# TensorE multiplies the identity by itself, 512 columns at a time, in its waits between the modulated queries and the routing

### What does this kernel compute?

```python
# end of _L1_conv_ref
modulator = jnp.clip(context_all @ w_mod + b_mod, -100.0, 100.0)
out = query * modulator @ w_proj + b_proj
# _L2_attn_ref, on the layer-normed tokens
proj = jnp.tanh(jnp.einsum('btd,ad->bta', x, Wp) + bp)
g = jax.nn.sigmoid(jnp.einsum('bta,oa->bto', proj, Wg))
return _windowed_sum(g * x, 16) / _windowed_sum(g, 16)
# _L2_ffn_ref, on the layer-normed tokens
logits = jnp.einsum('bsd,de->bse', x, gate_w) + gate_b
top_probs, top_idx = jax.lax.top_k(softmax(logits), 2)
dispatch = sum(one_hot(top_idx) * top_probs / sum(top_probs))
hidden = silu(x @ w1[e]) * (x @ w2[e])       # for each of 16 experts
return sum over e of dispatch[e] * (hidden @ w3[e])
```

### Which lines change?

A helper, `keep_busy`, is added to TensorE's program: it multiplies the identity (128 x 128) by itself repeated four times, 512 columns, into a bank that nothing reads before it is started anew, and signals nobody. It is called at six places; counted over the loops that is 18 products: one after each of the first three `qm_ready`, two after the projection, one before each of the first three `y_ready` waits, one after each `numer_done`, two after the first variance of the second norm, and one at the head of each of the four `logits`.

```diff
+            def keep_busy(bank, n=1):
+
+                for _ in range(n):
+                    mm(PS[bank][:, :], ident, K["ident"].unsqueeze(1).to_broadcast([P, 4, P]), start=True, stop=True)
+
@@
+            for k in range(1, NK):
+                pe.wait_ge(S("qm_ready"), k)
+                keep_busy(k - 1)
             pe.wait_ge(S("qm_ready"), NK)
             for b in range(B):
                 ins = mm(out_b(b), cols(qmC, b, P), K["proj"], start=False, stop=(b % 4 == 3))
                 if b % 4 == 3:
                     ins.then_inc(S("proj_ps"), 1)
 
+            keep_busy(3, 2)
             for k in range(NK + 2):
                 if k < NK:
+                    if k < 3:
+                        keep_busy(3)
                     pe.wait_ge(S("y_ready"), k + 1)
@@
-            pe.wait_ge(S("numer_done"), 4)
+            for n in range(4):
+                pe.wait_ge(S("numer_done"), n + 1)
+                keep_busy(6)
+            pe.wait_ge(S("ln_var"), NK + 1)
+            keep_busy(6, 2)
 
             pe.wait_ge(S("gate_split"), 1)
 
             def logits(quarter):
+                keep_busy(6)
                 h, r = quarter // 2, quarter % 2
```

### What did one profiled run look like?

The page is one execution under the profiler, slowest core; times in us unless marked ns, Lnnn a source line. Parts: engine busy times, 40 slices in busy tenths (PEclk is TensorE's granted clock), DMA queues, the critical chain, the costliest instruction groups (busy, mean ns, idle before and its releaser), DMA issues.

```text
span 560.4 us, 7722 instructions
## 1 busy us (share of the span) xinstructions
PE 481.0 (86%) x2209; PEld 373.8 (67%) x2209; DVE 391.0 (70%) x650; ACT 304.4 (54%) x550; POOL 295.5 (53%) x220
## 2 busy tenths in 40 slices
PE   5886999955748979999999999997779967998985
PEld 3752899733538846787788877875679866455553
DVE  3143227558485759898988989889776685878683
ACT  3113122302514268777877778776457755767672
POOL 2102596403113029898988989889550022566563
PEclk9698999996765599999999999999579979899998
DMA  7992400230000068553544535420000000000000
GB/s 262 426 259 49 82 0 2 54 41 0 0 0 1 3 241 290 175 213 150 220 154 164 211 150 222 152 75 0 1 0 1 1 1 0 0 20 9 19 9 19
DMA packets 18516, 51.50 MB, mean 92 GB/s; under 512 B 4416, under 2 KB 13248, under 8 KB 14016
## 3 DMA queue, kind: packets, MB, share of 16 engines
q1 hardware_dynamic: 18208, 50.20, 27.0%
q10 hardware_dynamic: 288, 1.05, 0.5%
HBM read 47.31 MB, written 1.31 MB: 87 GB/s over the span
## 4 chain that ended last, share of the span: by engine, by line
issue 29%; PE 28%; DVE 16%; POOL 16%; ACT 4%; DMA 4%; POOLq 1%; SPq 1%; DVEq 1%; ACTq 0%
PE ps L430 9%; POOL relwl L1470 6%; POOL hidl L1426 6%; DVE hid L1244 4%; POOL small L1412 3%; PE ps L515 2%; PE ps L633 2%; PE ps L500 2%; DVE xc L1098 1%; DVE small L1104 1%; PE ps L624 1%; DVE xc L1111 1%; DVE small L1096 1%; ACT hidh L883 1%; DMA dsp<-dsp_rows 1%
## 5 line engine op out<-in xcount | busy, mean ns | idle before, releaser
L1426 POOL TENSOR_TENSOR hidl<-hid,hidh 128x512 fp32r<-128x512 f32 x128 | 166.2, 1301 | 49.5 <-ACT hidh L883 41.2
L1237 DVE TENSOR_TENSOR prod<-dsp,ps 128x512 f32<-128x512 f32 x128 | 88.0, 687 | 23.5 <-PE ps L535 8.9
L883 ACT ACTIVATE hidh<-hid 128x512 fp32r<-128x512 f32 x128 | 80.9, 633 | 42.0 <-DVE hid L1244 41.5
L1244 DVE TENSOR_TENSOR hid<-prod,ps 128x512 f32<-128x512 f32 x128 | 86.9, 680 | 0.0
L1412 POOL TENSOR_TENSOR small<-small 128x8 f32<-128x8 f32 x16 | 29.6, 1849 | 101.9 <-DVE small L1106 101.9
L865 ACT ACTIVATE ps<-ps 128x512 f32<-128x512 f32 x128 | 74.3, 581 | 0.0
L1470 POOL TENSOR_TENSOR relwl<-relw,relwh 128x512 fp32r<-128x512 f32 x32 | 46.8, 1461 | 40.0 <-DVE relwh L1359 40.0
L561 PE MATMUL ps<-hidh,W3hl 128*128 128x512 f32 x128 | 51.3, 401 | 4.1 <-POOL hidl L1426 1.7
L530 PE MATMUL ps<-yS,W1h 128*128 (+1 forms) x128 | 52.1, 407 | 1.3 <-ACT dT L877 0.7
L534 PE MATMUL ps<-yS,W2h 128*128 (+1 forms) x128 | 50.4, 394 | 0.6 <-DVE prod L1237 0.6
L561 PE MATMUL ps<-hidl,W3hl 128*128 128x512 f32 x128 | 50.4, 394 | 0.0
(11 more groups left out here) (235 smaller groups left out, 945.2 us busy)
## 6 DMA issues: line engine op xcount, KB each, us to landing
dsp<-dsp_rows SPq DMA_DIRECT2D x31, 1024.0 KB, 4.7
band_w<-in_band SPq DMA_DIRECT2D x1, 3584.0 KB, 20.6
band_w<-in_band SPq DMA_DIRECT2D x1, 2560.0 KB, 12.5
band_w<-in_band SPq DMA_DIRECT2D x1, 1536.0 KB, 6.9
late<-in_late SPq DMA_DIRECT2D x1, 1209.5 KB, 25.2
xR<-in_x ACTq DMA_DIRECT2D x2, 512.0 KB, 5.2
w1raw<-in_L_ffn_w SPq DMA_DIRECT2D x2, 512.0 KB, 27.8
w2raw<-in_L_ffn_w SPq DMA_DIRECT2D x2, 512.0 KB, 12.4
```

The lines of the kernel that those rows point to most:

```text
L883: act.activation(hidh[e % 4][:, :], hid[e % 4][:, :], ACT.Copy).then_inc(S("hidh_sb"), 1)
L1237: TT(prod[e % 2][:, :], dsp[e // 4][:, e % 4, :], PS[2 + e % 2][:, :], ALU.mult).then_inc(S("prod_sb"), 1)
L1244: TT(hid[e % 4][:, :], prod[e % 2][:, :], PS[4 + e % 2][:, :], ALU.mult).then_inc(S("hid_sb"), 1)
L1426: TT(hidl[e % 4][:, :], hid[e % 4][:, :], hidh[e % 4][:, :].bitcast(F32), ALU.subtract).then_inc(S("hidl_sb"), 1)
```

### What were the times without the change?

| | before |
|---|---|
| time, median of 3 runs | 564.38 us (563.21 to 565.21) |
| time of the profiled execution | 562.2 us |
| span in its profile | 560.4 us |
| granted TensorE clock, mean over the span | 0.901 |
| TensorE matmul busy | 481.0 us (86%) |
| VectorE busy | 391.0 us (70%) |
| GpSimd busy | 295.5 us (53%) |

### What happened to the run time?

Run time went down by 1.5%.

The changed kernel takes 554.88 us (median of 6 runs, 554.60 to 557.62), the kernel before 563.56 us on the same occasions (6 runs, 563.21 to 565.21). The ratio is 0.9849, 95% interval 0.9827 to 0.9871: 8.7 us or 1.5% faster.

A forecast was written before the change was run, and what follows sets the result against it. From the logits on, TensorE at the lower clock was taken to bound the kernel. Logits 6.5 us earlier, dispatch turns perhaps 1, first norm 0.5 to 1: about 8 us, 564.4 to 556.5 us, range 552 to 564.5.

The forecast's parts named there:

- The path: From the logits on, TensorE sets the path: last quarter split at 178.4 us, turned only at 182.2, logits end 191.5.
- The level of the clock: After 160 us the clock stayed at 0.50 on busy 16-column matmuls; wider work brought it back (pair 1.97 to 1.07 us).
- The price of a filler: Each added 512-column f32 product on TensorE takes 0.9 us at full clock, 1.7 at half.
- The logits' sum: Second turn to logits' end: 20.2 us at half clock becomes 10.1, plus 3.6 for four products; ends near 185.0, 6.5 earlier.
- The turns behind the logits and the first norm: Dispatch turns at full clock gain perhaps 1 us; the first norm's turns and projections another 0.5 to 1.
- The window matmuls: No filler stands in the waits from 147 to 154 us, so nothing is expected from them.
- Fillers in waits cost nothing: 14 of the 18 added products sit in waits and should cost almost nothing.
- The rival: Wait after first turn or narrow logits drop the clock despite fillers; four cost 6.8 us, 571 us; chance of slower 0.14.
- the expert loop keeps its length: Behind the logits, routing on VectorE, row transfers and expert loop keep their length and just start earlier.

### Why was the prediction right?

The main cause of the 8.7 us is that TensorE made the transposes and the logits ahead of the routing at a granted clock of 1.00 instead of 0.50. From the second turn (eight transposes) to the end of the logits the kernel took 20.22 us before and 14.03 after, 6.2 us, although four of the added products (fillers), of 0.87 us each, had been put into that stretch. Which fillers do it was shown by leaving them out: with the eight around the projection and the first norm alone the kernel took 562.46 us (562.92 before) and that stretch 20.23 us; with the ten later ones alone (six in the waits behind the window matmuls, four in the logits) 556.36 us and 14.02.

- **The path.** The prediction said that TensorE, not the norm before it, sets the time from the logits on. It did: VectorE sat idle 6.6 us for the logits before, 0.4 us after.
- **The level of the clock.** The prediction read from one row, TensorE busy 10 us of 10 at 0.50, that matmuls of 16 columns do not bring the clock back, and from a pair of wide ones that those do. The row also holds eight transposes of 128 columns, so what it shows is that the two kinds of narrow work together do not. With that said both hold, and more: such work also loses the clock. With the four fillers in the logits taken out, the clock stood at 1.00 until 179 us and then fell to 0.50, with TensorE busy without a gap since 177.5, and the kernel took 561.20 us.
- **The price of a filler.** Forecast 0.9 us at full clock, 1.7 at half. The chain of the kernel after has 0.86 for each that lies on it, and the one that ran at half clock, in the kernel with the four in the logits alone, took 1.71 us.
- **The logits' sum.** Halving 20.2 us and adding 3.6 gave an end near 185.0 us, 6.5 earlier; the end came at 184.69, of which 0.6 was gained earlier and 6.2 here. The stretch took 14.03 us where the sum had 13.7. TensorE waits nowhere in it; the pieces take slightly more than half at the full clock, start to start 0.93 us for a turn that took 1.76 and 1.90 us for sixteen narrow matmuls that took 3.63.
- **The turns behind the logits and the first norm.** Forecast about 1 us and 0.5 to 1. From the end of the logits to VectorE's second dispatch product (an expert's values times their routing weights) it was 10.82 us before, 9.83 after and 10.91 with only the early eight, so 1.0; from the modulator matmuls to the first window matmul 37.70 us before and 37.17 after, so 0.5. The window matmuls, where no filler stands, gained nothing, as said: first window matmul to second turn 17.42 and 17.41 us.
- **Fillers in waits cost nothing.** The two right before the first turn end as its data comes: the split that this turn waits for ended 0.14 us ahead of it with the fillers and 0.15 us without.
- **The rival.** The clock was to fall in the wait after the first turn or among the narrow matmuls in spite of the fillers, and the four on the path to cost 1.7 us each, for 571 us. Half of its condition is real: the clock does fall among the narrow matmuls when nothing wide stands between them. Its price is not. With the four in the logits alone, begun at 0.50, only the first took 1.71 us; the clock was back at 1.00 by 178 us, behind that filler, a bias product of 256 columns and narrow matmuls, and the kernel took 559.40 us, still faster than before.

One term the prediction did not have. It said that the expert loop keeps its length and only starts earlier. In the profiled execution after, the clock fell at 193 us and the loop's first matmuls ran at half. TensorE's timeline after:

```profile
196.45 0.63 PE L551 MATMUL ps<-yS,W2l 128*128 128x512 f32 x1
...
201.31 0.39 PE L551 MATMUL ps<-yS,W2l 128*128 128x512 f32 x1
```

VectorE's second and fifth dispatch products before, and then after:

```profile
202.30 0.69 DVE L1237 TENSOR_TENSOR prod<-dsp,ps 128x512 f32<-128x512 f32 x1 [1.18 <-DMA dsp<-dsp_rows]
...
208.39 0.69 DVE L1237 TENSOR_TENSOR prod<-dsp,ps 128x512 f32<-128x512 f32 x1 [1.87 <-DMA dsp<-dsp_rows]
```

```profile
194.52 0.69 DVE L1253 TENSOR_TENSOR prod<-dsp,ps 128x512 f32<-128x512 f32 x1 [1.18 <-DMA dsp<-dsp_rows]
...
200.43 0.69 DVE L1253 TENSOR_TENSOR prod<-dsp,ps 128x512 f32<-128x512 f32 x1 [0.32 <-PE ps L551]
```

From the second to the fifth product it is 6.09 us before and 5.91 after. The loss at half clock is hidden: before, the fifth product waited 1.87 us for its row from DRAM, after it waits for TensorE instead. With the four fillers in the logits alone, where that opening ran at 1.00, the same steps took 5.18 us (198.47 to 203.65), 0.7 us less. The rest of that execution was 1.4 us longer than in the full change, so that a gain in the whole is not shown.

Predicted 556.5 us, measured 554.9; the forecast started from 564.4 us, the kernel before took 563.6 beside the changed one. Adding up the stretches within one execution each accounts for 7.9 us from the modulator matmuls to the fifth product, near the 8 us of the forecast. That agreement is closer than the measurement allows: up to 0.8 us of it stands on the row from DRAM that the fifth product waited for before. That the medians are 8.7 apart and the two profiled executions 7.2 is within the spread of single executions, up to 3.2 us ahead of the first filler and up to 2.3 behind the fifth product (352.01 us before, 352.77 after, 354.15 with the four in the logits alone), for which no cause was sought.

The Trainium skill, in "TensorE: Matmul & The Clock Gate", section "What's actually happening", has a monitor that sets TensorE's clock by how busy it has been recently. The traces agree for waits (0.83 and then 0.50 after 160 us before). They differ where the engine is busy by its records with 16-column matmuls and 128-column transposes: 10.00 us of 10 at 0.50 before, and a fall from 1.00 at 179 us without a gap in the kernel without the four fillers in the logits. Here the measurement decides.

### What carries over to other kernels?

Read the granted clock beside the busy time: a stretch in which TensorE is busy all the time and still at 0.50, on work that others wait for, can be made shorter by adding work. Put wide products into the waits ahead of such a stretch and also between its narrow matmuls, even on the path: here four of 0.87 us each bought back more than they cost. Without them the stretch took 16.52 us instead of 14.03, and those in the waits were worth 1.7 us of 8.7 by the medians. Stop where the next engine takes over the bound: here that was VectorE's routing, which waits only 0.4 us for TensorE now. Compare stretches within one execution as well as medians: single executions of these kernels differ by up to 3.2 us ahead of the first added product, as much as several of the effects looked for.

### What did the hardware show that was not expected?

- The clock is lost while TensorE is busy: with the fillers in the logits left out it went from 1.00 (177.5 to 179 us) to 0.50 (from 180) under back-to-back transposes and 16-column matmuls; which of the two does it is not separated.
- The same wait does not always have the same end. Ahead of the transposes of the second half's routing TensorE idled 2.53 us in the full change and 2.54 us with the four fillers in the logits alone, after the same instructions; the clock fell about 1.7 us behind that wait in the first (0.59 in the stretch from 193 to 194 us), and stayed at 1.00 through 203 us in the second. With the ten later fillers alone the wait was 2.53 us and the clock fell about 1.2 us behind it (0.82 from 194 to 195 us). The Trainium skill, "TensorE: Matmul & The Clock Gate", section "What's actually happening", has the monitor's window run free of what the kernel does, so that the moment of a change depends on where in it the work falls; these three runs agree with that, and are too few to show it.
